# Path attention in a Perceiver kernel: the first level in two pairs of groups

### What does this kernel compute?

```python
strict, incl = idx[:, None] > idx[None, :], idx[:, None] >= idx[None, :]
Mw  = where(strict, einsum('bhtd,bhsd->bhts', wh, wh) * bh[..., None], 0.0)
rhs = where(strict, einsum('bhtd,bhjd->bhtj', wh, kh) * bh[..., None], 0.0)
Bmat = solve_triangular(Mw + eye(t), rhs, lower=True)
qk = einsum('bhid,bhjd->bhij', qh, kh)
qw = where(incl, einsum('bhid,bhtd->bhit', qh, wh), 0.0)
logits = (qk - einsum('bhit,bhtj->bhij', qw, Bmat)) * SCALE
p = softmax(where(incl, logits, -1e30), axis=-1)
o = einsum('bhij,bhjd->bhid', p, vh)          # then o @ o_w.T
```

### What does the change do?

The set of instructions stays the same; their order changes in four places.
- POOL: a batch begins with level 0 and the first inverse of groups 0 and 1, then those of groups 2 and 3.
- PE: in level 0, X and T of groups 0 and 1, then X and T of groups 2 and 3. Other levels as before.
- DVE: for each pair, the transposes of its first inverse, then the copies of its logits, then those of its right sides. Before, all four transposes came first and then right side and logits alternated.
- The call of DVE's first inverse moves from the end of the batch before to the start of the batch (its place in DVE's order is the same).

```diff
@@ -1975,20 +1975,19 @@
                     return g_.tensor_tensor(dst[:], src.unsqueeze(2).broadcast_to([P, G, 2, T]),
                                             pair_mask[:].unsqueeze(1).unsqueeze(3).broadcast_to([P, G, 2, T]), ALU.mult)
 
-                def level(b, n):
-
-                    for h, gs in slots:
+                def level(b, n, these=slots):
+
+                    for h, gs in these:
                         pool.wait_ge(mq_sb, G * b + 2 * h + 2)
                         g_.tensor_tensor(cT[:, (NL * b + n) % 2, gs], mt_of(b, gs), pair(levelT[:, n, :]), ALU.mult
                                          ).then_inc(level_ready, 1)
 
-                def first_inverse(b):
-
-                    for h, gs in slots:
-                        g_.tensor_tensor(invT[:, b % 2, gs], mt_of(b, gs), pair(firstT[:]), ALU.mult).then_inc(first_step, 1)
-                        pool.wait_ge(first_step, 2 * b + h + 1)
-                        g_.tensor_tensor(invT[:, b % 2, gs], invT[:, b % 2, gs], pair(ident_c[:]), ALU.add
-                                         ).then_inc(firstT_ready, 1)
+                def first_inverse(b, h, gs):
+
+                    g_.tensor_tensor(invT[:, b % 2, gs], mt_of(b, gs), pair(firstT[:]), ALU.mult).then_inc(first_step, 1)
+                    pool.wait_ge(first_step, 2 * b + h + 1)
+                    g_.tensor_tensor(invT[:, b % 2, gs], invT[:, b % 2, gs], pair(ident_c[:]), ALU.add
+                                     ).then_inc(firstT_ready, 1)
 
                 def spread_w(b):
                     if b:
@@ -2008,8 +2007,9 @@
                 def batch(b):
                     if b:
                         pool.wait_ge(x_ps, G * NI * b)
-                    level(b, 0)
-                    first_inverse(b)
+                    for h, gs in slots:
+                        level(b, 0, ((h, gs),))
+                        first_inverse(b, h, gs)
                     if b:
                         pool.wait_ge(z_ps, G * b)
                     level(b, 1)
@@ -2130,21 +2130,22 @@
                         rhs_strips(b)
                         logits_from_solution(b - 1)
                     for n in range(NI):
-                        for g in range(G):
-                            pe.wait_ge(level_ready, 2 * (NL * b + n) + g // 2 + 1)
-                            pe.wait_ge(inv_ready, G * (NI * b + n) + g + 1)
-                            if n == 0:
-                                pe.wait_ge(*((log_sb, G * (b - 1) + g + 1) if b else (mq_sb, g + 1)))
-                            if b and g == 2 and n == 2:
-                                pe.wait_ge(pt_sb, 2 * b)
-                            if b and g == 2 and n == 3:
-                                pe.wait_ge(o_sb, b)
-                            small(g, 0, cT[:, (NL * b + n) % 2, g], inv[:, g]).then_inc(x_ps, 1)
-                        for g in range(G):
-                            if n == 0:
-                                pe.wait_ge(rhs_sb, G * b + g + 1)
-                            pe.wait_ge(x_sb, G * (NI * b + n) + g + 1)
-                            small(4 + g, 0, x[:, g], invT[:, b % 2, g]).then_inc(t_ps, 1)
+                        for these in ((0, 1), (2, 3)) if n == 0 else (range(G),):
+                            for g in these:
+                                pe.wait_ge(level_ready, 2 * (NL * b + n) + g // 2 + 1)
+                                pe.wait_ge(inv_ready, G * (NI * b + n) + g + 1)
+                                if n == 0:
+                                    pe.wait_ge(*((log_sb, G * (b - 1) + g + 1) if b else (mq_sb, g + 1)))
+                                if b and g == 2 and n == 2:
+                                    pe.wait_ge(pt_sb, 2 * b)
+                                if b and g == 2 and n == 3:
+                                    pe.wait_ge(o_sb, b)
+                                small(g, 0, cT[:, (NL * b + n) % 2, g], inv[:, g]).then_inc(x_ps, 1)
+                            for g in these:
+                                if n == 0:
+                                    pe.wait_ge(rhs_sb, G * b + g + 1)
+                                pe.wait_ge(x_sb, G * (NI * b + n) + g + 1)
+                                small(4 + g, 0, x[:, g], invT[:, b % 2, g]).then_inc(t_ps, 1)
                         if b and n:
                             (turn_probs, weigh, turn_out)[n - 1](b - 1)
                     for g in range(G):
@@ -2243,8 +2244,8 @@
                 def turn_inverse(b, g):
                     v.transpose(flatter(inv[:, g]), flatter(invT[:, b % 2, g])).then_inc(inv_ready, 1)
 
-                def first_inverse(b):
-                    for g in range(G):
+                def first_inverse(b, groups):
+                    for g in groups:
                         dve.wait_ge(firstT_ready, 2 * b + g // 2 + 1)
                         turn_inverse(b, g)
 
@@ -2274,10 +2275,13 @@
                                     den[:].unsqueeze(2).broadcast_to([P, 16, 16]), ALU.mult).then_inc(o_sb, 1)
 
                 def batch(b):
-                    for g in range(G):
-                        rhs_out(b, g)
+                    for these in ((0, 1), (2, 3)):
+                        first_inverse(b, these)
                         if b:
-                            log_out(b - 1, g)
+                            for g in these:
+                                log_out(b - 1, g)
+                        for g in these:
+                            rhs_out(b, g)
                     if b:
                         maxima(b - 1)
                     for n in range(NI):
@@ -2296,11 +2300,8 @@
                         dve.wait_ge(first_sb, G * b + g + 1)
                         dve.wait_ge(w_ps, G * b + g + 1)
                         v.tensor_tensor(sol[:, g], y[:, g], low(4 + g), ALU.subtract).then_inc(sol_sb, 1)
-                    if b + 1 < B:
-                        first_inverse(b + 1)
 
                 mq_out(0)
-                first_inverse(0)
                 for b in range(B):
                     batch(b)
                 for g in range(G):
```

### What did one profiled run look like?

One profiled execution on the slowest core, in us unless ns is written; L12 is line 12 of the kernel. 1 busy time (PEld: TensorE's weight loads), 2 busy tenths in 40 slices (PEclk: granted clock), 3 DMA queues, 4 the chain that ended last, 5 costly groups with the idle time before them and its releaser, 6 DMA issues. The chain is left out here.

```text
span 2885.2 us, 72779 instructions
## 1 busy us (share of the span) xinstructions
PE 2444.3 (85%) x32208; PEld 1743.3 (60%) x32208; DVE 1741.4 (60%) x2753; ACT 1049.5 (36%) x1558; POOL 719.9 (25%) x735
## 2 busy tenths in 40 slices
PE   5888888898987899988888886787589999998598
PEld 2555555555554455545555554553388888887487
DVE  4565565566654444469999993914866666664500
ACT  2444444444434111145555553024333333332211
POOL 6920000000000000013323324002166666663200
PEclk9999999999998889989999997898799999998699
DMA  2100001001000011222232211001000000000131
GB/s 75 40 21 25 36 21 40 21 21 40 21 2 23 0 34 38 64 83 70 72 102 70 70 53 51 1 0 34 2 4 3 3 4 4 3 4 2 59 146 44
DMA packets 23551, 101.48 MB, mean 35 GB/s; under 512 B 4824, under 2 KB 9837, under 8 KB 16494
## 3 DMA queue, kind: packets, MB, share of 16 engines
q1 hardware_dynamic: 23278, 97.31, 10.5%
HBM read 96.25 MB, written 1.05 MB: 34 GB/s over the span
## 5 line engine op out<-in xcount | busy, mean ns | idle before, releaser
L609 DVE TENSOR_TENSOR xa_probT<-psum,xa_minus_max_spread 128x2048 f32<-128x2048 f32 (+1 forms) x112 | 239.5, 2139 | 167.9 <-PE psum L353 167.5
L592 DVE TENSOR_REDUCE xa_minus_max_parts<-psum 128x4 f32<-128x1600 f32 (+1 forms) x128 | 233.8, 1827 | 166.1 <-PE psum L334 166.1
L522 ACT ACTIVATE xa_probT<-xa_probT,zero_column 128x2048 f32<-128x2048 f32 (+1 forms) x112 | 210.5, 1880 | 271.6 <-DVE xa_probT L609 271.6
L1982 POOL TENSOR_TENSOR pa_cT<-pa_mt_and_minus_qw,pa_levelT 128x512 f32<-128x512 f32 x160 | 200.1, 1273 | 135.4 <-DVE pa_mt_and_minus_qw L2240 125.3
L1264 POOL TENSOR_TENSOR tk_exp_all<-tk_exp_all,tk_exp_left 128x577 f32<-128x577 f32 x64 | 120.9, 1890 | 352.9 <-ACT tk_exp_left L1385 352.9
L2051 PE MATMUL psum<-pa_inv,pa_cT 64*64 64x64 f32 x4096 | 161.6, 234 | 51.5 <-DVE pa_prob L2257 42.6
L2210 ACT ACTIVATE pa_x<-psum 128x256 f32<-128x256 f32 x256 | 98.4, 384 | 287.8 <-PE psum L2051 279.2
L2051 PEld LDWEIGHTS psum<-pa_inv,pa_cT 64*64 64x64 f32 x4096 | 147.4, 147 | 62.6 <-POOL pa_cT L1982 46.2
L701 POOL MEMSET la_v<- 128x512 f32 x1 | 0.5, 525 | 735.2 <-remote 735.2
L334 PE MATMUL psum<-xa_kT,xa_qb 32*128 32x400 f32 (+1 forms) x1024 | 126.9, 566 | 66.2 <-DVE xa_probT L609 45.2
L324 PE MATMUL psum<-xa_wv,xa_ctxT 64*128 64x256 f32 x1248 | 179.6, 395 | 3.3 <-ACT xa_v L515 2.2
(11 more groups left out here) (461 smaller groups left out, 4692.6 us busy)
## 6 DMA issues: line engine op xcount, KB each, us to landing
xa_ctxT<-in_xa_ctx SPq DMA_DIRECT2D x16, 1344.0 KB, 5.8
tk_ctx<-in_ctx SPq DMA_DIRECT2D x16, 1248.0 KB, 5.5
tk_ctxT<-in_ctxT SPq DMA_DIRECT2D x16, 1200.8 KB
ec_w<-in_ec_w SPq DMA_DIRECT2D x16, 1024.0 KB, 6.8
m_gate_up<-in_m_gate_up SPq DMA_DIRECT2D x17, 256.0 KB, 2.6
m_down<-in_m_down SPq DMA_DIRECT2D x17, 128.0 KB, 2.4
ff_w<-in_ff_w SPq DMA_DIRECT2D x2, 1024.0 KB
x_resident<-in_x SPq DMA_DIRECT2D x1, 1024.0 KB, 4.9
```

Source lines behind the costliest of these rows:

```text
L522: a_(o, o, ACT.Exp, bias=core.zero[0:w]).then_inc(e_done, 1)
L592: v_.tensor_reduce(part[:, :, n // 4, n // 2 % 2 + 2 * (n % 2)], ps[:, 0:4, 0:z - a], AX.X, ALU.max, negate=True).then_inc(m_used, 1)
L609: v_.tensor_tensor(o[:, :, 0:chunks], got[:, :, 0:chunks], shift[0:w, h].rearrange("p j r n -> p (j r) n").unsqueeze(2).broadcast_to([w, 8 ...
L1982: g_.tensor_tensor(cT[:, (NL * b + n) % 2, gs], mt_of(b, gs), pair(levelT[:, n, :]), ALU.mult).then_inc(level_ready, 1)
```

### What were the times without the change?

| | us |
|---|---|
| median of 3 runs (2875.68 to 2893.51) | 2883.48 |
| the profiled execution | 2886.82 |
| its span, first to last instruction | 2885.2 |
| PE busy in the span | 2444.3 (85%) |
| DVE busy | 1741.4 (60%) |
| ACT busy | 1049.5 (36%) |
| POOL busy | 719.9 (25%) |

### What happened to the run time?

Faster: a run takes 1.4% less time than it did.

| | before | changed |
|---|---|---|
| median, us | 2882.11 | 2842.38 |
| lowest to highest, us | 2875.68 to 2893.51 | 2840.49 to 2842.67 |
| ratio | | 0.9856, 95% interval 0.9825 to 0.9888 |
| profiled execution, us | 2886.82 | 2840.49 |
| its span, us | 2885.2 | 2838.1 |

The changed kernel is 39.7 us, 1.4%, faster; 2848 us was forecast. Windows of the changed kernel, columns as in rows 1: batch 0, batches 1 to 14, and of these batch 6 and batch 13.

What follows compares the result with a forecast made beforehand. A chain crossing engines in path attention's batch loop, from POOL's second sum to DVE's subtraction, was taken as the bound. Terms of 21, 1.3 and 13 us sum to 35.3; less 3.3 for the runs' median: 2848 us, range 2836 to 2864.

Steps and rivals of the forecast that it cites:

- pair 0's sum: POOL, start of a batch: pair 0's inverse ready at +5.28 us instead of +6.51, pair 1's still at +9.07.
- copies of pair 0: DVE: these fit into former idle time, done by +8.0 us; maxima end at +12.37 instead of +13.77.
- X of 0: PE, level 0: first products of group 0 start at +7.65 us, once PE leaves the logits; formerly +10.67.
- The term of order: Batches 1 to 15: the new order saves 1.4 us each, 21 us in all, bounds 14 to 23.
- Batch 0: The batch without logits: two of its four T move around the gap between pairs, 1.3 us, bounds 0 to 1.7.
- The clock: PE in the batch loop: its clock no longer falls once its 2.85 us stand is split, 13 us, bounds 0 to 13.
- the first: Rival: PE's clock still falls in most batches of the loop, only the order gains, 22 us: 2861 us; chance 0.15.
- The third: Rival: PE at half clock from the idle at +12.7 until level 2, 25 us slower, 2908 us; chance 0.04.
- the second: Rival: no effect, as another chain in the batch, for instance POOL, ends just behind; 2880 us, chance 0.07.
- the fourth: Rival: more than forecast, with rows outside the loop gaining too; 2836 us, chance 0.06.
- the tightest place: PE, level 0: T of pair 0 fits before X of group 2 with 0.5 us to spare.
- the remaining 1.1 us stand of DVE: DVE waits at the second pair's transposes until +9.11, groups 2 and 3's copies queued behind: 1.1 us lost, as before.

Runs made afterwards that it cites:

- `pool_pe_only`: The kernel before with POOL's and PE's parts of the change, DVE in its old order; ratio 0.9999 (0.9979 to 1.0019).
- The filled kernel: The kernel before, with PE repeating group 3's logits product five times into unread columns; ratio 0.9958, median 2872.3 us.
- `change_again`: The changed kernel run once more, nothing altered; ratio to the kernel before 0.9867, median 2843.7 us.
- `dve_only`: The kernel before with DVE's new order alone, POOL and PE in their old order; ratio 0.9868, median 2850.7 us.
- `dve_eight_copies`: The changed kernel, but DVE makes all eight copies before the second pair's transposes; ratio to the kernel before 0.9817, 2833.8 us.
- `dve_two_copies`: The kernel before with DVE's new order alone, but only two logits copies ahead of the second transposes; ratio 0.9919, 2862.0 us.

### Why was the prediction right?

The steps in the order of the prediction, with what the traces show:

- POOL: pair 0's sum was to end at +5.28; it ended at +5.29. Pair 1's at +9.07; +9.09. Right.
- DVE: copies of pair 0 at 6.45, 6.9, 7.25, 7.58; they started at 6.46, 6.93, 7.27, 7.60. Maxima at +11.15; +11.12. Right.
- PE: X of 0 at +7.65, T of 0 at +8.9, X of 2 at +10.35, T of 2 at +11.6; they started at 7.64, 8.85, 10.35 and 11.60. T of pair 0 was over by +10.0, 0.35 us ahead of X of 2. The prediction gives 0.5 us to spare, but its own two times are 0.35 apart as well. The starts are right.
- The term of order: 1.4 us a batch. It measured 33.98 - 32.36 = 1.62, or 24.3 us for 15 batches against 21 in the sum, and beyond the bounds of 1.55 and 23. This is the term that was too small. The four copies are 1.32 of it, as forecast; the end of DVE's row is 0.3 instead of 0.1. The step is the subtraction's start "when the maxima end, at +12.4". It started at +12.24, 0.08 us before the maxima ended, since it reads nothing that they write: it starts 1.12 us after a reduction of 1.20 us. In the kernel before it started 1.30 us after (2545.32 against 2544.03), held by the first T, as `pool_pe_only` shows, where T is earlier and it is 1.14. The prediction held a closer start as a bound only, and took no account of T.
- Batch 0: 1.3 us, measured 30.96 - 29.16 = 1.8, just beyond the bound of 1.7. Neither DVE's part (30.97) nor POOL's and PE's (31.25) shows it alone; it needs both.
- The clock: 13 us if it no longer falls. Batches 1 to 14 lay 16 us above 14 undisturbed ones; with the change they lie 457.62 - 14 x 32.36 = 4.6 us above. That is 11.4 us given back, and 1 us in batch 15. Batch 6 alone keeps 2.4 us of the 4.6. The filled kernel shows the cause by itself with 13.4 us. The mechanism is shown, the size was nearly right.

The loop gained 35.9 us up to batch 15 and 2.6 us in it, 38.5 us in all, against 35.3 forecast. The medians differ by 39.7. That the two profiled executions differ by 46.3 is the earlier start of the loop, 7.4 us, which belongs to the scatter of the stages ahead.

Of the rivals, the first (the clock falls at the new short idles) did not happen: the new waits of 0.35 and 0.53 us came in every batch, and the clock fell in one of fourteen, 12 us behind the later of them, and in none in `change_again`. Nor did it fall behind a wait of 1.43 us in `dve_only`. The Trainium skill's rule in TensorE: Matmul & The Clock Gate, section "A second HAM failure mode: psum-queue depth-cycling", would have had the clock swing; the runs do not agree with it for this pattern. The third (half clock until level 2) did not happen either, nor the second (no effect). The median of 2842.4 us lies between the forecast and the fourth (2836 us); the loop alone gave 38.5 us, the rest is within the scatter of the other stages.

The prediction's view of the parts was less sharp than its sum. It gave POOL's and PE's new orders a place in the chain, and called the room for T of pair 0 the tightest place. `dve_only` shows that neither order is needed for batches 1 to 14 at DVE's pace, and that the room did not matter. One slip of adding up: four fifths of 0.68 and the 0.06 of rival 4 are 0.60, not 0.62, and the rest is 0.36. It also priced the remaining 1.1 us stand of DVE as a cost that was there before; `dve_eight_copies` shows that 1.19 us a batch were still to be had there.

What stays open: how often the clock falls in the stages ahead of the loop and why that differs from execution to execution; what decides whether the sixth batch falls; and whether POOL's and PE's new orders make a disturbed batch shorter. No run here varied that.

### What carries over to other kernels?

Where an in-order engine waits for a slow producer, put ahead of that wait all work whose inputs are there already: here it was worth about 0.33 us for each copy, until the next engine became the bound. A new order on three engines is best priced one engine at a time: two of the three had slack and gave an undisturbed batch nothing until the third was faster. And a stand of PE can cost time though its length is not on the chain, by the clock that falls behind it: filled, it left an undisturbed batch at 34 us and took the falls away. An idle of 2.85 us was followed by a fall in 23 of 28 batches, one of 1.43 us in none of 28.

### What did the runs show of the hardware?

- More matmuls made a kernel faster: 40 idle products a batch, 2.5 us of PE's time, took 13.4 us off fourteen batches, since the granted clock stayed whole, and 0.4% off the kernel (ratio 0.9958, 0.9942 to 0.9974).
- DVE begins an independent subtraction 0.08 us before the reduction ahead of it ends (2505.09 against 2503.97 + 1.20), and copies with 0.41 us each start 0.33 us apart.
- A stand of 2.85 us between batches of 64x64 products was followed by half clock in 11 of 14 batches and in 12 of 14 (`pool_pe_only`), one of 1.43 us in none of 28 (`dve_only`, `dve_two_copies`).
- One stretch of 352 matmul records took 116 or 133 us by the granted clock (0.81 or 0.68), which is over two fifths of what this change gained. A single pair of executions can be wrong about the gain by as much.
